# Latent attention: the weighted sum of the values as one f32 product per key tile, with one exponential

**Trace summary.** The page is one execution under the profiler, slowest core; times in us unless marked ns, Lnnn a source line. Parts: engine busy times, 40 slices in busy tenths (PEclk is TensorE's granted clock), DMA queues, the critical chain, the costliest instruction groups (busy, mean ns, idle before and its releaser), DMA issues. The chain is left out here.

```text
span 3110.6 us, 45539 instructions
## 1 busy us (share of the span) xinstructions
PE 2673.3 (86%) x14748; PEld 2123.1 (68%) x14756; DVE 1830.4 (59%) x3414; ACT 1114.3 (36%) x1897; POOL 820.4 (26%) x566
## 2 busy tenths in 40 slices
PE   4797987978946669999469999999999999999997
PEld 3565665656632445555249989898898988989997
DVE  5646547456499655555675565655656565565554
ACT  3474664755736223333122222232222222222221
POOL 4774846837610422221240020201102020020000
PEclk9697896987968679999779999999999999999999
DMA  2000000000000000000120000000000000000001
GB/s 79 1 1 2 1 2 1 1 1 1 1 28 0 15 1 1 0 0 0 15 68 0 0 27 0 27 0 0 27 0 27 0 13 13 0 14 0 0 0 54
DMA packets 35502, 32.87 MB, mean 11 GB/s; under 512 B 12044, under 2 KB 32960, under 8 KB 35264
## 3 DMA queue, kind: packets, MB, share of 16 engines
q1 hardware_dynamic: 35248, 30.48, 3.3%
q10 hardware_dynamic: 144, 1.05, 0.1%
HBM read 27.33 MB, written 4.19 MB: 10 GB/s over the span
## 5 line engine op out<-in xcount | busy, mean ns | idle before, releaser
L1819 ACT ACTIVATE hF<-psum,b1c 128x512 f32<-128x512 f32 x512 | 353.2, 690 | 1094.8 <-PE psum L1875 1030.0
L1743 DVE CAST hS_hi<-hF 128x512 fp32r<-128x512 f32 x512 | 280.0, 547 | 606.8 <-ACT hF L1819 602.0
L1887 PE MATMUL psum<-W_hi,hS_hi 128*128 128x256 f32 x2048 | 580.3, 283 | 36.4 <-DVE hS_lo L1744 36.4
L1887 PE MATMUL psum<-W_hi,hS_lo 128*128 128x256 f32 x2048 | 581.0, 284 | 0.0
L1887 PE MATMUL psum<-W_lo,hS_hi 128*128 128x256 f32 x2048 | 580.8, 284 | 0.0
L1887 PEld LDWEIGHTS psum<-W_hi,hS_hi 128*128 128x128 f32 x2048 | 392.7, 192 | 65.2 <-DVE hS_lo L1744 40.1
L1887 PEld LDWEIGHTS psum<-W_lo,hS_hi 128*128 128x128 f32 x2048 | 392.8, 192 | 19.4
L1744 DVE TENSOR_TENSOR hS_lo<-hF,hS_hi 128x512 fp32r<-128x512 f32 x512 | 384.1, 750 | 17.6
L1887 PEld LDWEIGHTS psum<-W_hi,hS_lo 128*128 128x128 f32 x2048 | 392.5, 192 | 0.0
L1667 POOL TENSOR_TENSOR W_hi<-rawe,ones 128x2048 fp32r<-128x2048 f32 x16 | 59.1, 3691 | 1048.9 <-DVE X L1767 1001.2
L1875 PE MATMUL psum<-zT_hi,W_hi 128*128 (+1 forms) x1024 | 325.5, 399 | 0.5 <-DVE L L1700 0.5
(11 more groups left out here) (336 smaller groups left out, 4421.7 us busy)
## 6 DMA issues: line engine op xcount, KB each, us to landing
rawe<-in_L_ffn_W_dram SPq DMA_DIRECT2D x16, 1024.0 KB, 5.3
X<-in_x_dram SPq DMA_DIRECT2D x4, 1024.0 KB, 11.7
out_dram<-X SPq DMA_DIRECT2D x4, 1024.0 KB, 8.5
ZE<-in_L_ffn_b_dram ACTq DMA_DIRECT2D x1, 1024.0 KB, 4.9
H<-in_L_ffn_w_down_dram SPq DMA_DIRECT2D x1, 704.0 KB, 7.6
H<-in_L_ffn_w_gate_dram SPq DMA_DIRECT2D x1, 640.0 KB, 4.4
H<-in_L_ffn_w_up_dram SPq DMA_DIRECT2D x1, 640.0 KB, 5.7
rWl<-in_L_xattn_Wlkv_dram SPq DMA_DIRECT2D x1, 512.0 KB
```

Source lines behind the costliest of these rows:

```text
L1743: link(dve.tensor_copy(hS["hi"][:, f % 4, :], hF[:, f % 2, :]))
L1819: act.activation(hF[:, f % 2, :], bank[4 + f % 4][:], ACT.Gelu_apprx_tanh, bias=b1c[:, u, f:f + 1]).then_inc(s["h"], 1)
L1887: i = pe.matmul(bank[t][:, 0:D], hS[x][:, f % 4, t * P:(t + 1) * P], W2[y][:, u, f, :], start=f == 0 and m == 0, stop=f == F1 - 1 and m == 2)
```

**Starting point.**

| | before |
|---|---|
| time, median of 3 | 3120.97 us |
| span of the profiled execution | 3110.6 us |
| PE busy | 2673.3 us (86%) |
| DVE busy | 1830.4 us (59%) |
| ACT busy | 1114.3 us (36%) |
| POOL busy | 820.4 us (26%) |
| latent attention, first and last product with the values | 129.6 and 847 us |
| one low part on POOL (L381) | 1.29 us |
| one exponential on ACT (L624, L625), 128x512 | 0.60 us |
| granted TensorE clock, 157 to 217 us | 1.00 |

**Computes.**

```python
xn = layernorm(x, ln_x_g, ln_x_b)            # x: the context, 77 rows of 192
ln = layernorm(latents, ln_l_g, ln_l_b)      # latents: the 1024 rows of 256
q = ln @ Wq.T
kv = jnp.concatenate([xn @ Wkv.T, ln @ Wlkv.T], axis=1)
k, v = (kv[..., :INNER], kv[..., INNER:])
qn = rmsnorm(q, qn_g) * SCALE
kn = rmsnorm(k, kn_g)
attn = jnp.einsum('bhid,bhjd->bhij', qn, kn)
attn = jnp.where(full_mask[:, None, None, :], attn, -jnp.finfo(attn.dtype).max)
attn = jax.nn.softmax(attn, axis=-1)
out = jnp.einsum('bhij,bhjd->bhid', attn, v)
return out.transpose(0, 2, 1, 3).reshape(b, m, INNER) @ Wo.T + bo
```

**Change tried.** The split of the values and of the weights is dropped. ScalarE writes one f32 exponential per tile into a ring of four buffers, and TensorE multiplies it with the f32 values in one product. VL, VH, PH and PL, and the functions that made the low parts, are gone.

```diff
-    V, VH = k.sb_twice(("V", [P, NK, H0, E0 + 2], F32), ("VH", [P, NK, H0, E0 + 2], F32R), ctx)
+    QK2 = sb("QK2", [P, N1 - TB // 2, 2 * H0, E0])
+    V = sb("V", [P, NK, H0, E0 + 2])
...
-    PH = sb("PH", [P, 4, CH], F32R)
-    PR = G[:].rearrange("p u h e -> p u (h e)")
-    PL = [x[:, i].rearrange("p h a e -> p (h a e)") for x in (QAs, KAs) for i in range(2)]
+    PR = sb("PR", [P, 4, CH])
...
-    def low_part(eng, b, m):
-        n = b * NB + m
-        eng.wait_ge(s["ex"], n + 1)
-        if m >= 4:
-            eng.wait_ge(s["av"], n - 3)
-        r = C if m % NK == 0 else P
-        eng.tensor_tensor(PL[m % 4][0:r, :], PR[0:r, m % 2, :], f32(PH[0:r, m % 4, :]), ALU.subtract)\
-            .then_inc(s[low_made(b, m)[0]], 1)
...
-                    pool.tensor_tensor(vl, v, one, ALU.mult).then_inc(link.sem, 1)
...
-                    link(pool.tensor_tensor(vl, v, f32(vl), ALU.subtract))
-                    link(pool.tensor_tensor(vh, v, one, ALU.mult))
-                pool.sem_inc(s["vs"], 1)
...
-                for m in range(NB):
-                    if low_made(0, m)[0] == "pl":
-                        low_part(pool, b, m)
...
-                for m in range(NB - NU + 1, NB, 2):
-                    low_part(dve, b, m)
-                    if m - (NB - NU) == LAG:
-                        norm_out(H0 - 2, 1)
-                    if m - (NB - NU) == NK + LAG - 1:
-                        norm_out(H0 - 1, 0)
+                norm_out(H0 - 2, 1)
+                norm_out(H0 - 1, 0)
                 norm_out(H0 - 1, 1)
...
                         act.wait_ge(s["sc"], n + 1)
-                        if m >= 2:
-                            made, count = low_made(b, m - 2)
-                            act.wait_ge(s[made], count)
...
-                        act.activation(PR[0:r, m % 2, :], bank[4 + m % 2][0:r, :], ACT.Exp, **bias)
-                        act.activation(PH[0:r, m % 4, :], bank[4 + m % 2][0:r, :], ACT.Exp, **bias).then_inc(s["ex"], 1)
+                        act.activation(PR[0:r, m % 4, :], bank[4 + m % 2][0:r, :], ACT.Exp, **bias).then_inc(s["ex"], 1)
...
-                    made, count = low_made(b, m)
-                    pe.wait_ge(s[made], count)
-                    if m == 0:
-                        pe.wait_ge(s["vs"], b + 1)
-                    elif kt == 0:
+                    pe.wait_ge(s["ex"], n + 1)
+                    if m and kt == 0:
                         pe.wait_ge(s["ou"], b * H0 * nq + m // NK)
                     r = C if kt == 0 else P
-                    high, low = PH[0:r, m % 4, :], PL[m % 4][0:r, :]
-                    for i, (v, w) in enumerate(((VH, high), (VL, high), (VH, low))):
-                        mm = pe.matmul(bank[6][0:E0 + 1, :], v[0:r, kt, h, 0:E0 + 1], w,
-                                       start=kt == 0 and i == 0, stop=kt == NK - 1 and i == 2)
-                    mm.then_inc(s["av"], 1)
+                    pe.matmul(bank[6][0:E0 + 1, :], V[0:r, kt, h, 0:E0 + 1], PR[0:r, m % 4, :],
+                              start=kt == 0, stop=kt == NK - 1).then_inc(s["av"], 1)
```

More of the change, by code:

```diff
@@ L315, in latent_attention @@
     QK1 = sb("QK1", [P, TB // 2, 2 * H0, E0])
-    QK2, VL = k.sb_twice(("QK2", [P, N1 - TB // 2, 2 * H0, E0], F32), ("VL", [P, (N1 - TB // 2) * 2 * D], F32R), ctx)
-    VL = VL[:, 0:NK * H0 * (E0 + 2)].rearrange("p (k h e) -> p k h e", k=NK, h=H0)
-    V, VH = k.sb_twice(("V", [P, NK, H0, E0 + 2], F32), ("VH", [P, NK, H0, E0 + 2], F32R), ctx)
+    QK2 = sb("QK2", [P, N1 - TB // 2, 2 * H0, E0])
+    V = sb("V", [P, NK, H0, E0 + 2])
     ss = sb("ss", [P, N1, 2 * H0])
@@ L394, in _ @@
             link(pool.memset(f32(KB[E0:E0 + 1, :, :]), 1.0))
-            link(pool.memset(f32(VH[:, :, :, E0:E0 + 1]), 1.0))
-            link = Link(pool, s["pool"])
+            link(pool.memset(V[:, :, :, E0:E0 + 1], 1.0))
             with pool.Fori(0, B) as b:
-                link.turn(b * 7)
                 for j in range(N1):
```

**Predicted.** TensorE was taken to bound the kernel: +10.5 us in three heads and +2.2 in the last, +12.7 per sequence, +51 in four; less 1.5 per sequence, plus a few for half clock, about +43 net: 3164 us, range 3138 to 3192.

**After the run.** Run time went up by 1.5%.

The changed kernel takes 3165.47 us, the median of 4 runs (3159.91 to 3171.36), against 3118.1 us of before beside it (3112.67 to 3123.69): a ratio of 1.0149, 95% interval 1.013 to 1.0168. That is 1.5 us from the forecast of 3164 us. As a difference it is +47.4 us against the +43 us forecast, since the kernel before took 3118.1 us in these runs and 3121 us in those that the forecast started from. The trace shows that it came about in a different way.

What follows compares the result with a forecast made beforehand.

Steps and rivals of the forecast that it cites:

- holds the engine for 0.98 us: Product with the values on TensorE: one plain f32 product takes 0.98 us against 0.70 for three, 0.28 us more per tile.
- in the first three heads none of that sets the end: First three heads of a sequence: the removed exponential, GpSimd low part (1.29 us each) and value splitting do not set the end.
- 1.5 us per head for waits: First three heads: some 1.5 us less waiting for low parts and the bank of the sums, leaving +3.5 us a head.
- another 1.5 us at the end of each sequence: End of each sequence: some 1.5 us comes back because no low part is waited for.
- The last head: Last head of a sequence: pace passes from ScalarE (1.33 us per tile) to TensorE, 26.1 us against about 24, +2.2 us.
- The tiles at half clock: Start of a sequence: tiles run at half clock add a few us to the loss.
- The other side: Heads: f32 product costs only about 0.75 us, every wait goes, about 3100 us; faster by over 0.5% given 0.06.

**Why the time was right and the sum behind it wrong.**

The change takes three things at once, and the runs separate them. The main cause of the slower kernel is a pair of losses of 41 and 32 us: an f32 product that is dearer on TensorE than three rounded ones, and a VectorE cast that is held up by GpSimd once per sequence. The work that was removed pays back 29 us. The three make +44 us; the +47 us of the result is against runs of the kernel before that were some 3 us faster (3118.1 us) than those beside the experiments (3121.0 and 3122.2 us).

- **The f32 product is dearer on the engine that sets the pace: +41 us, as foreseen in kind and half in size.** With the held cast out of the way, the changed kernel takes 3133.2 us with one f32 product per tile and 3091.9 us with three fp32r products in its place. The prediction said that TensorE bounds the heads and that one f32 product takes longer than three rounded ones; both hold (a head takes 30.35 us instead of 28.16, half of the last head 12.70 instead of 11.95, and the exponentials wait 224.8 us for scores). The mis-sized term is the product: "holds the engine for 0.98 us", 0.28 us more than three rounded ones. It measured 0.86 to 0.87 us, so 0.16 to 0.17 us more. The 0.98 us was read in another layer, up to the start of a transpose whose own weight load began only with it; where the transposes behind the new product have their first load during it, they start 0.87 us after it. At 0.28 us 288 tiles would make 81 us, against 41 to 46 measured. The page FP8 and Floating Point Precision of the Trainium skill, section TensorE Precision Notes, says that a true f32 product takes four passes through the array; with a third of the 0.70 us of three fp32r products taken for one pass, an estimate by that page is 4 x 0.233 = 0.93 us. The trace comes close, with 0.86 to 0.87 us; it has two records for each product and does not count the passes.

- **The step that failed: "in the first three heads none of that sets the end", of GpSimd's removed work, and no term for what its removal moves: +32 us.** The sum had no term for a stage ahead of the heads. GpSimd's split of the values was off the critical path, and for that very reason was taken as free; but it kept the eight additions of the output bias behind it away from VectorE. With it gone they start right behind GpSimd's last gamma product, where 15 us lay between before, and so beside the last casts from SBUF to SBUF, and the cast of the last query tile takes 6.30 us instead of 0.85, once per sequence. A wait that holds these additions back until the casts are done brings the changed kernel from 3165.5 to 3133.2 us; moving the same additions forward in the kernel before, with nothing else changed, costs 18 us (3140.6 against 3122.2 us) and shows the same cast of 6.29 us. Of the 32 us, 24 are the held stage itself. Some 7 lie at the start of the heads, where TensorE reached its full 2.4 GHz later with the cast held; they are no fixed price, for with three rounded products in place of the f32 one the same wait gave 28 us back. The page GPSIMD Engine Reference of the Trainium skill, section Key points, says that GpSimd shares its SBUF interfaces with VectorE and that the two contend where VectorE's instruction is in a two-port mode or has two SBUF inputs. The traces agree for the subtraction, which has two SBUF inputs (3.78 us beside a GpSimd instruction of 3.60 us), and with VectorE's reductions from PSUM, which kept their 1.21 us beside the same additions; the held cast has one SBUF input, and its mode is in no trace.

- **What the removed work gives back: -29 us, over-credited.** With three rounded products per tile and the cast free, one exponential instead of two and no low parts take the kernel from 3121.0 to 3091.9 us. In the traces about 14 us of that is the pace of the heads, 10 us lies in the first half heads, where the clock rose earlier, and 3 us ahead of them. The prediction credited 1.5 us per head for waits; it is 0.7 us. It credited another 1.5 us at the end of each sequence, and that did not come: from the start of the last half head to the first copy of turned outputs the changed kernel takes 17.17 us, 1.1 us more than before, and with three rounded products 15.20 us, which is 0.9 us less than before with 0.7 of it the quicker half head.

- **The last head: read wrongly in the main.** The prediction said that ScalarE sets the pace of the last head before and that it passes to TensorE. In the trace of the kernel before, TensorE's tiles stand 1.14 to 1.24 us apart for most of that head, which is five products of 0.23 us with hardly a gap. The 1.33 us per tile was an average with the breaks at the ends of the half heads in it; only there did TensorE wait for ScalarE, 1.9 us in that head, until the sums were copied out. In the changed kernel the tiles stand 1.33 us apart.

- **The tiles at half clock: said to "add a few", they gave some back.** In the second sequence the kernel before ran the first ten microseconds of its heads at 1.2 GHz, the changed one about one. The first half head of sequences two to four fell from 16.1 to between 13.6 and 14.4 us, though it holds the dearer product. What sets the point at which the clock rises was not tested.

- **The other side** (a product of 0.75 us and no waits left, 3100 us) did not come, because the product did not get that cheap.

So the forecast of 3164 us met 3165.5 because errors cancelled, which is luck. A product charged some 37 us too much stood in for a held cast of 28 to 32 us that had no term, and for a credit for the removed work that was some 9 us too large. That credit was 38 us in the forecast: 18 for waits, 6 at the ends of the sequences, some 11 for a last head taken to be ScalarE's, and 2 us that the sum does not give, as four times 12.7 us less 6 is 45 us and not 43, and the half clock was to add to it. A time that comes out as forecast does not show that its terms did; the stages of the two traces do.

**What to carry to other kernels.**

Work off the critical path also sets when the work behind it on its engine runs. Before an instruction of GpSimd is removed, look at what will slide forward into its place and at what VectorE does from SBUF to SBUF at that moment: one wait was worth 32 us here. The sign stood in the trace of the kernel before: the cast that took 6.30 us later took 0.43 us with GpSimd idle and 1.39 us beside one GpSimd instruction of 1.26 us. Where TensorE sets the pace, compare the turns of the products and not their number: one f32 product (0.86 us) is dearer than three fp32r ones (0.70 us). That does not make the three rounded products of one rounded value a way out, for they lack the low parts; a kernel that keeps the low parts has to make them. And the cost of an instruction is read where its neighbours are like those of the new place, from the start of one to the start of the next of the same kind.

**What the runs showed of the hardware.**

- VectorE's cast of 128x512 from SBUF ended about 0.3 us after the GpSimd work that ran beside it, whatever that took: 0.85 us beside one instruction of 0.72 us, 1.39 us beside one of 1.26 us, 6.30 us beside eight additions that followed each other without a gap (0.69 us each, 5.49 us in all). With GpSimd idle it took 0.43 us. Eight short instructions held it like one long one.
- The start that a matmul behind an f32 product shows can lie within the product's second record: a score product showed 0.80 us from such a start, and 0.48 or less at full clock elsewhere.
- The point at which the clock rose differed from sequence to sequence and from kernel to kernel. With the additions held back beside the f32 product TensorE was at 2.4 GHz from the start of the heads in all four sequences, and the first half head took 13.15 to 13.17 us; with the cast held, and TensorE idle for 5.70 us behind it, 13.61 to 14.40 us. It isn't the idle time alone: the kernel before had no such gap, and in its second sequence the clock rose ten microseconds into the heads. Nor is it the held cast alone: with three rounded products in the changed kernel and the cast held, the clock rose some eleven microseconds into the heads of the second sequence and within five in the others.
